# A language-model block with routed experts: the last two sequences computed densely by expert pairs

## The chip, the cores and the metric

The kernel runs on one core of one Trainium2 chip. The time is what the device takes for one execution, in microseconds. Below, TensorE, Vector (VectorE), ScalarE, GpSimd and SyncE are the core's engines; in the profile they are PE (PEld for its weight loads), DVE, ACT, POOL and SP. SyncE and GpSimd issue transfers, which the core's 16 DMA engines carry out.

## The reference, cut to what matters

32 sequences of 512 tokens. Each token's n-grams (2, 3, 4) are hashed to rows of three tables, projected, passed through an attention without softmax, and then through a layer of 64 experts of which 6 are used per token, beside a shared expert. The last stage:

```python
scores = xf @ w_gate.T
top_vals, top_idx = jax.lax.top_k(scores, TOP_K)          # 6 of 64
expert_weights = jax.nn.softmax(top_vals, axis=-1)
comb = jnp.zeros(scores.shape).at[arange(T)[:, None], top_idx].set(expert_weights)
x1 = jax.nn.silu(jnp.einsum('td,eid->tei', xf, w1))       # 64 experts, inner 64, width 128
x3 = jnp.einsum('td,eid->tei', xf, w3)
y = jnp.einsum('tei,eid->ted', x1 * x3, w2)
routed = jnp.einsum('ted,te->td', y, comb)
shared = jax.nn.silu(xf @ w_sg.T) * (xf @ w_su.T) @ w_sd.T
return routed + shared
```

As written each token meets all 64 experts, and `comb` is zero for 58 of them. Everything is float32.

## The kernel before

The program is five streams of instructions, one for each engine, that meet at semaphores. All streams walk through the same 52 rounds (and three empty ones) of 8 slots each. In round t they do:

- **First half of sequence t** (hash rows gathered by GpSimd, projection, attention) and **second half of sequence t - 1** (norm, router, shared expert, ranking of the tokens by expert). After the second half the sum so far is written to `out` (`res`), to be read back later.
- **Send (dispatch) of sequence t - 2**: GpSimd scatters each of the 512 tokens' rows to 6 places in `x_dram`, sorted by expert: 4 chunks of 128 tokens x 6 = 24 indirect DMAs (line 496).
- **Quads**: sequences are taken in groups, `GROUPS = (4, 8, 8, 8, 4)`. Of a group, `x_dram` holds blocks of 128 rows that belong to one expert; a quad is 4 blocks. The groups have 40, 64, 64, 64 and 40 quads. A quad is loaded by SyncE (`x_rows`, and each block's weights `w_exp`: 1 + 4 DMAs, `load_quad`), transposed by TensorE (907), copied by ScalarE (541), raised by TensorE (1042), gated by ScalarE (545) and Vector (876), lowered by TensorE (1052), copied out (555) and stored to `y_dram` by SyncE (415, `store_quad`). A quad's three steps on TensorE are spread over three ticks; SyncE loads a quad two ticks ahead.
- **Combine (fetch) of one earlier sequence**, once all quads of its group are stored: GpSimd gathers 24 tiles `y_got` (507), and in the next round Vector adds them, weighted, in four chunks of 6 additions to `acc` (867, `add_up`), in slots 1, 3, 5 and 7. `y_got` has 8 buffers, so GpSimd can be two sequences ahead of Vector, no more.

The function `rounds()` fixes which quads and which combine fall into which round: 6 quads without a combine, 11 with one, 5 from round 34 on. In rounds 34 to 45 each round has 5 quads and one fetch; in rounds 46 to 51 fetches alone. Order within a stream is the written order; an engine waits at an instruction until its semaphores allow it, and all behind it waits too.

Of the kernel before, what the change touches and what calls it, by code (L numbers as in the profile page):

```python
# [28 lines left out]

GROUPS = (4, 8, 8, 8, 4)
# [13 lines left out]
X_RING, W_RING, Y_RING = 3, 4, 4  # L47
LAYOUTS = 2
# [5 lines left out]
def quads_in(t, fetches):  # L54

    if t >= SEQS + 2:
        return 5
    return 11 if fetches else 6


def rounds():

    dispatch, quads, combine = [], [], []
    next_q, next_c = 0, 0
    done_q = [0, 0]
    t = 0
    while next_c < SEQS:
        d = [t - 2] if 0 <= t - 2 < SEQS else []
        c = []
        if next_c < SEQS and done_q[-1] >= QUAD0[GROUP_OF[next_c] + 1]:  # L70
# [10 lines left out]
        next_c += len(c)  # L81
        dispatch.append(d)
        quads.append(q)
        combine.append(c)
        t += 1
    return dispatch, quads, combine


def build(nc, x, emb, proj_t, rows, basis_t, coeff_t, wg_t, sg_t, su_t, sd_t, experts, x_dram, y_dram, out):
    ctx = ExitStack()  # L90
    with ctx:
# [56 lines left out]
        xn2_t = sb("xn2_t", [P, SEQ_LEN])  # L148
        s_gate_t = sb("s_gate_t", [P, SHARED, SEQ_LEN])
# [41 lines left out]
        idx = sb("idx", [P, SEQS, CHUNKS, TOP_K], U32)  # L191
        weight = sb("weight", [P, SEQS, CHUNKS, TOP_K])
# [30 lines left out]
        tmp_f = early[:, base + 4 * W:base + 7 * W].rearrange("p (a t) -> p a t", a=3)  # L223
        id_f = h1[:, 0:NGRAMS, :]
# [82 lines left out]

        block = ctx.enter_context(nc.Block())

        dispatch, quads, combine = rounds()  # L310
# [3 lines left out]
        combine += [[]] * 3  # L314
        last_quad = QUAD0[-1] - 1
# [28 lines left out]
        def slot_ticks(t, slot):  # L344
            n = len(tick_plan[t])
            return tick_plan[t][n * slot // SLOTS:n * (slot + 1) // SLOTS]

# [17 lines left out]
        def _(sp):  # L365
# [50 lines left out]

            loaded = 0
            for t in range(ROUNDS):
# [5 lines left out]
                for slot in range(SLOTS):  # L424
                    for q, u, y in slot_ticks(t, slot):
                        if q is not None and q + 2 == loaded and q + 2 <= here[-1]:
                            load_quad(q + 2)
                            loaded = q + 3
                        if y is not None:
                            store_quad(y)  # L430
                    if slot == 0:
# [23 lines left out]
            for b in range(ACC_RING):  # L455
                sp.wait_ge(s_out[b], 16 * (SEQS // ACC_RING))
# [76 lines left out]
        def _(act):  # L533
# [23 lines left out]

            act.wait_ge(s_ident, 3)
            for t in range(ROUNDS):
                a, b = t, t - 1  # L560
                for slot in range(SLOTS):
# [18 lines left out]
                    if 0 <= b < SEQS:  # L580
                        if slot == 1:
                            act.wait_ge(s_xn2t_ps, b + 1)
                            act.activation(xn2_t[:, :], ps_d[:, :], ACT.Copy).then_inc(s_xn2t, 1)
# [4 lines left out]
                        if slot == 4:  # L588
                            act.wait_ge(s_shift, b + 1)
                            act.activation(expo[:, :, :], expo[:, :, :], ACT.Exp).then_inc(s_exp, 1)  # L590
                    for q, u, y in slot_ticks(t, slot):
# [8 lines left out]
        def _(dve):  # L600
# [134 lines left out]
            def second_half(s, slot):  # L735
# [27 lines left out]
                if slot == 5:  # L763
# [4 lines left out]
                    dve.memset(seen16[:, 0, :], 0.0)  # L768
                    for c in range(CHUNKS):
                        dve.drain()  # L770
                        last = dve.tensor_tensor(seen16[:, c + 1, :], seen16[:, c, :], mask16[:, c, :], ALU.add)
                    last.then_inc(s_mask, 1)
                    dve.wait_ge(s_exp, s + 1)
                    dve.tensor_tensor(struck[:, :, :], mask16[:, :, :], expo[:, :, :], ALU.mult)
# [5 lines left out]
                    dve.tensor_tensor(comb[:, s % RANK_RING, :, :], struck[:, :, :],  # L780
                                      inv_total[:, :, None].to_broadcast([P, CHUNKS, EXPERTS]), ALU.mult)
                if slot == 6:
# [90 lines left out]

            def raised(q):
# [3 lines left out]
            for t in range(ROUNDS):  # L878
                a, b = t, t - 1
                for slot in range(SLOTS):  # L880
# [13 lines left out]
                    if slot == SLOTS - 1 and 0 <= b < SEQS:  # L894
                        lay_out(b)
                    for q, u, y in slot_ticks(t, slot):
# [4 lines left out]
        def _(pe):  # L901
# [78 lines left out]
            def second_half(s, slot):  # L980
# [5 lines left out]
                if slot == 2:  # L986
                    pe.wait_ge(s_xn2t, s + 1)
                    if s:
                        pe.wait_ge(s_rank, s)
                        pe.wait_ge(s_laid, s)  # L990
                    if s == 0:
                        pe.wait_ge(s_shared, 64)
                    for c in range(CHUNKS):
                        last = pe.matmul(ps_e[:, c * EXPERTS:(c + 1) * EXPERTS], chunk(xn2_t, c), wg[:, :],
                                         start=True, stop=True)
                    last.then_inc(s_route_ps, 1)
                if slot in (2, 4):
# [3 lines left out]
                    pe.matmul(ps_d[:, :], chunk(sg, m), xn2_t[:, :], start=True, stop=True).then_inc(s_sgate_ps, 1)  # L1001
                if slot in (3, 4):
# [5 lines left out]
                    pe.matmul(ps_e[:, :], chunk(su, m), xn2_t[:, :], start=True, stop=True).then_inc(s_slin_ps, 1)  # L1008
# [7 lines left out]
                if slot == 6:  # L1016
# [38 lines left out]

            for t in range(ROUNDS):
                a, b = t, t - 1
                for slot in range(SLOTS):
                    if a < SEQS:
                        first_half(a, slot)  # L1060
                    if 0 <= b < SEQS:
                        second_half(b, slot)
                    for q, u, y in slot_ticks(t, slot):
# [42 lines left out]
```

## Time and profile before

| | |
|---|---|
| median of 3 runs | 2513.81 us (2510.96 to 2514.78) |
| the profiled execution | 2510.8 us, span 2509.1 us |
| TensorE clock granted, mean | 0.764 of full |
| busy: TensorE, Vector, ScalarE, GpSimd | 59%, 55%, 28%, 74% |
| bytes moved | 490.53 MB, mean 195 GB/s |

The span is the time from the first to the last instruction; the profiled execution's own time lies 1.7 us above it. A busy share is a mean over all stages. In the last 200 us TensorE and ScalarE have nothing to do.

### The profile page before, as it was taken

To read this page: it belongs to the slowest core of one execution; us is meant where nothing else is said; L and a number is where in the kernel's file an instruction comes from. 1 tells how busy PE (TensorE), PEld (TensorE's weight loads), DVE (VectorE), ACT (ScalarE), POOL (GpSimd) and SP (SyncE) were. 2 spreads that over 40 slices of the span, in tenths; PEclk is the share of its full clock that TensorE was granted. 3 is DMA by queue.
4 is the path that set the end of the run, shared out by engine and by line. 5 is a ranking of instruction groups with operands and counts; after the bars stand their busy time and mean duration, and the time that the engine had idled before them with its cause. 6 is when DMAs were issued, how large, how long until landed. Compare 5 with 4: busy or idle time off the path is not lost.

```text
span 2509.1 us, 42864 instructions
## 1 busy us (share of the span) xinstructions
PE 1468.5 (59%) x11377; PEld 1165.2 (46%) x11377; DVE 1375.7 (55%) x6253; ACT 704.7 (28%) x1474; POOL 1850.6 (74%) x1940
## 2 busy tenths in 40 slices
PE   4554567776666675777677777537566655554000
PEld 3443456555555554555565655436444434443000
DVE  5567666666665566666655666545653333333222
ACT  1111133333233332333333433213332222222000
POOL 6377777777677777777777777777777777777776
PEclk8777778888877877888888888768776776676555
DMA  6963346666537775665677878547788888887222
GB/s 239 381 248 137 97 121 190 176 181 181 152 114 222 229 207 170 194 180 174 189 229 229 248 228 238 164 122 234 210 250 256 249 246 241 239 248 206 69 71 62
DMA packets 570883, 490.53 MB, mean 195 GB/s; under 512 B 59793, under 2 KB 527506, under 8 KB 570642
## 3 DMA queue, kind: packets, MB, share of 16 engines
q1 hardware_dynamic: 509202, 361.85, 47.6%
q0 software_dynamic: 61440, 125.95, 17.6%
q8 instruction: 92, 1.51, 0.3%
q14 instruction: 149, 1.22, 0.2%
HBM read 298.81 MB, written 188.74 MB: 194 GB/s over the span
## 4 chain that ended last, share of the span: by engine, by line
POOL 44%; PE 18%; issue 17%; DVE 16%; DVEq 3%; DMA 1%; ACT 0%; POOLq 0%; SPq 0%
POOL y_got L507 28%; POOL x_dram L496 12%; POOL gath L483 4%; PE ps_b L945 3%; PE ps_u L1042 2%; PE ps_e L1008 2%; DVE xn L701 2%; PE ps_y L1052 1%; PE ps_a L970 1%; PE ps_x L907 1%; DVE stats L679 1%; PE ps_b L955 1%; DVE spent L855 1%; PE ps_a L907 1%; PE ps_b L977 1%
## 5 line engine op out<-in xcount | busy, mean ns | idle before, releaser
L496 POOL DMA_INDIRECT x_dram<-xn,idx x768 | 750.5, 977 | 290.6 <-issue 232.0
L507 POOL DMA_INDIRECT y_got<-y_dram,idx x768 | 728.4, 948 | 234.1 <-issue 233.5
L1042 PE MATMUL ps_u<-x_cols,w_exp 128*64 128x128 f32 x4352 | 388.7, 335 | 160.6 <-DVE hid L876 159.4
L867 DVE SCALAR_TENSOR_TENSOR acc<-y_got,weight,acc 128x128 f32<-128x128 f32 x768 | 270.8, 353 | 346.8 <-DMA y_got<-y_dram,idx 290.9
L483 POOL DMA_INDIRECT gath<-emb,ids x384 | 365.6, 952 | 118.2 <-issue 116.0
L1042 PEld LDWEIGHTS ps_u<-x_cols,w_exp 128*64 128x64 f32 x4352 | 308.1, 170 | 221.5 <-issue 212.6
L907 PE MATMUL ps_x<-ident,x_rows 128*128 128x128 f32 x1088 | 209.9, 326 | 280.3 <-DMA x_rows<-x_dram 279.7
L907 PEld LDWEIGHTS ps_x<-ident,x_rows 128*128 128x128 f32 x1088 | 152.3, 168 | 348.5 <-DMA x_rows<-x_dram 305.3
L541 ACT ACTIVATE x_cols<-ps_x 128x512 f32<-128x512 f32 x272 | 162.1, 596 | 415.6 <-PE ps_x L907 377.7
L876 DVE TENSOR_TENSOR hid<-gated,ps_u 128x256 f32<-128x256 f32 x272 | 113.6, 418 | 300.3 <-ACT gated L545 299.4
L1052 PE MATMUL ps_y<-w_exp,hid 64*128 64x128 f32 x2176 | 242.3, 352 | 0.8 <-ACT y_rows L555 0.8
L555 ACT ACTIVATE y_rows<-ps_y 128x256 f32<-128x256 f32 x544 | 179.0, 381 | 114.1 <-PE ps_y L1052 111.8
L1052 PEld LDWEIGHTS ps_y<-w_exp,hid 64*128 64x128 f32 x2176 | 181.1, 233 | 63.7 <-issue 62.6
L545 ACT ACTIVATE gated<-ps_u 128x256 f32<-128x256 f32 x272 | 104.5, 384 | 359.1 <-PE ps_u L1042 356.3
L855 DVE SCALAR_TENSOR_TENSOR spent<-place,comb 128x64 f16<-128x64 f32 x768 | 168.7, 282 | 0.0
L907 PE MATMUL ps_d<-ident,xn 128*128 128x128 f32 x128 | 32.8, 406 | 165.5 <-DVE xn L701 165.5
L748 DVE TENSOR_TENSOR s_hid_t<-s_gate_t,ps_e 128x512 f32<-128x512 f32 x64 | 43.9, 687 | 132.8 <-PE ps_e L1008 132.8
L945 PE MATMUL ps_b<-proj,emb_t 128*128 128x128 f32 x768 | 114.8, 317 | 1.8 <-DVE emb_t L709 1.8
L945 PEld LDWEIGHTS ps_b<-proj,emb_t 128*128 128x128 f32 x768 | 110.2, 231 | 6.3 <-issue 5.0
L970 PE MATMUL ps_a<-scores,xn 128*128 128x128 f32 x256 | 68.4, 360 | 73.3 <-DVE scores L729 73.3
L907 PEld LDWEIGHTS ps_d<-ident,xn 128*128 128x128 f32 x128 | 22.5, 208 | 171.5 <-DVE xn L701 171.2
L907 PE MATMUL ps_a<-ident,xn 128*128 128x128 f32 x128 | 35.0, 427 | 113.8 <-DVE xn L701 113.8
(165 smaller groups left out, 2191.5 us busy)
## 6 DMA issues: line engine op xcount, KB each, us to landing
w_exp<-experts SPq DMA_DIRECT2D x1088, 128.0 KB
x_rows<-x_dram SPq DMA_DIRECT2D x272, 256.0 KB
y_dram<-y_rows SPq DMA_DIRECT2D x272, 256.0 KB
x_dram<-y_rows SPq DMA_DIRECT2D x12, 4096.0 KB, 27.6
x_dram<-xn,idx POOLq DMA_INDIRECT x768
y_got<-y_dram,idx POOLq DMA_INDIRECT x768
out<-res SPq DMA_DIRECT2D x32, 256.0 KB, 4.0
acc<-out SPq DMA_DIRECT2D x32, 256.0 KB, 4.6
```

Of the source, the lines that this page charges most:

```text
L483: pool.indirect_dma_start(gath[:, s % 2, n, c, :], None, emb[n], bass.IndirectOffsetOnAxis(ap=ids[:, n, at:at + 1], axis=0)).then_inc(s_ga ...
L496: pool.indirect_dma_start(x_dram[g % BUFS], bass.IndirectOffsetOnAxis(ap=idx[:, s, c, k:k + 1], axis=0), xn2[:, s % XN_RING, c, :], None). ...
L507: pool.indirect_dma_start(y_got[:, r % YG_RING, k, :], None, y_dram[g % BUFS][0:QUADS[g] * QUAD * P, :], bass.IndirectOffsetOnAxis(ap=idx[ ...
L541: act.activation(x_cols[:, q % 2, :], ps_x[:, :], ACT.Copy).then_inc(s_xc, 1)
L555: act.activation(y_rows[:, q % Y_RING, h::2, :], ps_y[h][:, 0:PAIRS * P].rearrange("p (a d) -> p a d", a=PAIRS), ACT.Copy).then_inc(s_y, 1)
L855: dve.scalar_tensor_tensor(out=spent[:, c, k, :], in0=place[:, c, :], scalar=place8[:, c, k:k + 1], in1=comb[:, s % RANK_RING, c, :], op0= ...
L867: last = dve.scalar_tensor_tensor(out=part, in0=y_got[:, r % YG_RING, k, :], scalar=weight[:, s, c, k:k + 1], in1=part, op0=ALU.mult, op1= ...
L876: dve.tensor_tensor(hid[:, q % 2, :], gated[:, :], ps_u[:, PAIRS * P:2 * PAIRS * P], ALU.mult).then_inc(s_hid, 1)
L907: last = pe.transpose(chunk(dst, c), part, ident[:, :])
L945: last = pe.matmul(chunk(ps_b, c), emb_t[:, n, c * P:(c + 1) * P], proj[:, n, :], start=(n == 0), stop=(n == NGRAMS - 1))
L1042: last = pe.matmul(ps_u[above, at], w_exp[:, q % W_RING, j, half * INTER:(half + 1) * INTER], chunk(x_cols[:, q % 2, :], j), start=True, s ...
L1052: last = pe.matmul(chunk(ps_y[j % 2], j // 2), chunk(hid[above, q % 2, :], j // 2), w_exp[above, q % W_RING, j, P:2 * P], start=True, stop ...
```

## The change

Sequences 30 and 31 are no longer routed. `ROUTED` is 30, the groups are (4, 8, 8, 8, 2), and the last group has 28 quads instead of 40. For the two dense sequences there is no send, no fetch and no ranking. Their weights `comb` are transposed (TensorE and ScalarE, `comb_t`) and stored to DRAM as 64 rows (experts) of 512 tokens.

The dense work is 64 units, one for each of 32 expert pairs and each sequence. A unit: gate = pair's w1 times all 512 tokens (`ps_a`), Silu on ScalarE, linear = w3 (`ps_b`), product on Vector, times the weights of the pair, and w2 accumulated over all pairs in a bank of the sequence (`ps_d`, `ps_e`). A unit's last matmul is issued two steps later. The pair's weights (128 rows of 1536 bytes) come once per pair in `w_pair`, 4 buffers. The weights of the pair's two experts are spread: each of two rows of `comb_dram` is copied to 64 partitions of a `gath` buffer, 6 buffers. SyncE loads 4 units ahead. Units start in round 34: 2 a round beside quads, up to 9 a round afterwards, which makes 24 in rounds 34 to 45, 36 in 46 to 49, and 4 with the two ends in round 50. At the end each sequence's sum is transposed back, added to what `out` holds, and stored.

Quads come 5 a round from round 32 on (the limit of 11 now ends at `ROUTED + 2`). Sequences 12 to 19 are fetched in rounds 32 to 39 as before; round 40 has no combine, and the last quad of the fourth group (231), on whose store the fetch of sequence 20 waits, is the second quad of round 40. Before it was the fifth of round 37.

```diff
-GROUPS = (4, 8, 8, 8, 4)
+DENSE = 2
+ROUTED = SEQS - DENSE
+EXPERT_PAIRS = EXPERTS // 2
+BATCH = 2
+GROUPS = (4, 8, 8, 8, 2)
+PAIR_RING, SPREAD_RING, UNIT_LEAD = 4, 6, 4
+UNITS_BESIDE, UNITS_ALONE = 2, 9
...
-    if t >= SEQS + 2:
+    if t >= ROUTED + 2:
         return 5
...
+def unit_stream():
+    stream, ends = [], []
+    for first in range(0, DENSE, BATCH):
+        batch = range(first, min(first + BATCH, DENSE))
+        units = [("unit", d, p) for p in range(EXPERT_PAIRS) for d in batch]
+        stream += units[:2] + ends + units[2:]
+        ends = [("end", d, 0) for d in batch]
+    return stream + [("none", 0, 0)] * 2 + ends
...
+        u = []
+        if t >= SEQS + 2:
+            u = stream[next_u:next_u + (UNITS_BESIDE if q else UNITS_ALONE)]
...
+            def load_unit(n):
+                e = unit_of[n]
+                _, d, p = e
+                pair = pair_of(e)
...
+                if n == 0 or pair_of(unit_of[n - 1]) != pair:
+                    if pair >= PAIR_RING:
+                        sp.wait_ge(s_low_ps, units_through(pair - PAIR_RING))
+                    sp.dma_start(w_pair[:, pair % PAIR_RING, :], expert_pairs[p, :, :]).then_inc(s_w_pair[pair % PAIR_RING], 16)
...
+                if n >= SPREAD_RING:
+                    sp.wait_ge(s_weighed, n - SPREAD_RING + 1)
+                sp.dma_start(spread[:, n % SPREAD_RING, :],
+                             comb_dram[d, 2 * p:2 * p + 2, :][:, None, :].to_broadcast([2, INTER, SEQ_LEN])
+                             ).then_inc(s_spread[n % SPREAD_RING], 16)
...
+            def unit_gate(e):
+                n = unit_no[e]
+                act.wait_ge(s_gate_ps, n + 1)
...
+                act.activation(silu[:, n % 2, :], ps_a[:, :], ACT.Silu).then_inc(s_silu, 1)
...
+            def unit_hidden(e):
+                n = unit_no[e]
+                dve.wait_ge(s_silu, n + 1)
+                dve.wait_ge(s_lin_ps, n + 1)
+                dve.tensor_tensor(silu[:, n % 2, :], silu[:, n % 2, :], ps_b[:, :], ALU.mult).then_inc(s_product, 1)
+                dve.wait_ge(s_spread[n % SPREAD_RING], 16 * (n // SPREAD_RING + 1))
+                dve.drain()
+                dve.tensor_tensor(weighed[:, n % 2, :], silu[:, n % 2, :], spread[:, n % SPREAD_RING, :],
+                                  ALU.mult).then_inc(s_weighed, 1)
...
+            def unit_raise(i, e, low):
...
+                    else:
+                        pe.wait_ge(s_silu, n)
...
+                    pe.matmul(ps_a[:, :], w_pair[:, pair % PAIR_RING, 0:P], dense_x[:, e[1], :],
+                              start=True, stop=True).then_inc(s_gate_ps, 1)
+                if low[0] == "unit":
...
+                    pe.wait_ge(s_weighed, m + 1)
...
+                    pe.matmul((ps_d, ps_e)[d % BATCH][:, :], w_pair[:, pair_of(low) % PAIR_RING, 2 * P:3 * P], weighed[:, m % 2, :],
+                              start=(p == 0), stop=(p == EXPERT_PAIRS - 1)).then_inc(s_low_ps, 1)
+                if e[0] == "unit":
+                    if n:
+                        pe.wait_ge(s_product, n)
+                    pe.matmul(ps_b[:, :], w_pair[:, pair % PAIR_RING, P:2 * P], dense_x[:, e[1], :],
+                              start=True, stop=True).then_inc(s_lin_ps, 1)
```

In the built program the spread's transfer has the source pattern 2 x 64 (step 0) x 512 and the destination pattern 128 partitions x 1 x 512.

What moved, in the order of the instructions. GpSimd, the end of its stream, before (the names are those of the list above):

```order
L496 DMA x_dram<-xn,idx 32768x128 x24
L507 DMA y_got<-y_dram,idx 128x128 x24
L496 DMA x_dram<-xn,idx 32768x128 x24
L507 DMA y_got<-y_dram,idx 128x128 x24
L496 DMA x_dram<-xn,idx 32768x128 x24
L507 DMA y_got<-y_dram,idx 128x128 x456
```

And now:

```order
L611 DMA gath<-emb,ids 128x128 x12
L624 DMA x_dram<-xn,idx 32768x128 x24
L635 DMA y_got<-y_dram,idx 128x128 x24
L624 DMA x_dram<-xn,idx 32768x128 x24
L635 DMA y_got<-y_dram,idx 128x128 x456
```

The 48 sends of sequences 30 and 31 and the 48 fetches of two sequences, which stood between them, are gone; the 456 fetches at the end are 19 sequences before and now, but now start with sequence 11 and end with 29.

SyncE, slots 1 to 3 of a round beside quads, before:

```order
L405 DMA w_exp<-experts 128x256
L415 DMA y_dram<-y_rows 128x4x128
L454 DMA out<-acc 128x4x128
L396 DMA x_rows<-x_dram 128x4x128
L401 TENSOR_LOAD owner_row
L401 ISA x8
```

And now (`gath<-comb_dram` is the spread of a unit four ahead):

```order
L488 DMA w_exp<-experts 128x256
L498 DMA y_dram<-y_rows 128x4x128
L580 DMA out<-acc 128x4x128
L509 DMA w_pair<-expert_pairs 128x384
L514 DMA gath<-comb_dram 128x1x512
L479 DMA x_rows<-x_dram 128x4x128
L484 TENSOR_LOAD owner_row
L484 ISA x8
```

A pair's weights and a spread now stand in the same queue ahead of a quad's x load; a second spread stands in slot 7.

TensorE, in slot 3 of a round beside quads, where before only the quads' rows of 907, 1042 and 1052 follow each other, as in

```order
L907 MATMUL ps_x<-ident,x_rows 128x128 x4
L1042 MATMUL ps_u<-x_cols,w_exp 64x128 x8
L1052 MATMUL ps_y<-w_exp,hid 128x128 x4
L907 MATMUL ps_x<-ident,x_rows 128x128 x4
L1042 MATMUL ps_u<-x_cols,w_exp 64x128 x8
```

there now stands

```order
L1241 MATMUL ps_y<-w_exp,hid 128x128 x4
L1259 MATMUL ps_a<-dense_x,w_pair 128x512
L1267 MATMUL ps_d<-s_hid_t,w_pair 128x512
L1272 MATMUL ps_b<-dense_x,w_pair 128x512
L1087 MATMUL ps_x<-ident,x_rows 128x128 x4
L1231 MATMUL ps_u<-x_cols,w_exp 64x128 x8
```

The unit's three matmuls come ahead of the slot's quad; the middle one belongs to the unit two before.

## Rows read from the trace of the kernel before

**Rows 1.** The page: span; busy us, share of the span, instructions.
```profile
span 2509.1 us, 42864 instructions
...
PE 1468.5 (59%) x11377; PEld 1165.2 (46%) x11377; DVE 1375.7 (55%) x6253; ACT 704.7 (28%) x1474; POOL 1850.6 (74%) x1940
```
**Rows 2.** Groups of GpSimd: count, busy us, mean ns of one, idle before, releasers.
```profile
L496 POOL DMA_INDIRECT x_dram<-xn,idx x768 | 750.5, 977 | 290.6 <-issue 232.0 <-DVE idx L851 58.6
L507 POOL DMA_INDIRECT y_got<-y_dram,idx x768 | 728.4, 948 | 234.1 <-issue 233.5 <-DMA y_dram<-y_rows 0.3 <-DVE acc L867 0.3
```
**Rows 3.** Last sends and fetches: count, min/median/max ns, first and last start.
```profile
L496 POOL DMA_INDIRECT x_dram<-xn,idx x48: 965/969/1222, 1837.9 to 1928.9; - x48
...
L507 POOL DMA_INDIRECT y_got<-y_dram,idx x480: 940/944/1174, 1869.2 to 2500.0; - x160
```
**Rows 4.** Waits from 1970 to 2290: us in total, times, longest.
```profile
PE ps_x L907 <- DMA x_rows<-x_dram: 140.7, 49, 5.2
DVE acc L867 <- DMA y_got<-y_dram,idx: 101.2, 34, 5.6
```
**Rows 5.** Windows: length, busy us of each engine, clock, DMA share, GB/s.
```profile
1973.00:2003.00 30.00, 16.42 (x142) 12.66 (x140) 10.46 (x29) 8.17 (x20) 22.68 (x25) 0.73 0.86 244
2060.20:2091.40 31.20, 17.58 (x141) 13.71 (x141) 11.15 (x31) 8.20 (x20) 23.58 (x26) 0.66 0.86 238
...
2331.00:2361.00 30.00, 0.00 (x0) 0.00 (x0) 8.73 (x26) 0.00 (x0) 22.71 (x24) 0.50 0.26 70
```
**Rows 6.** SyncE in order of time, round 38: start us, length, what.
```profile
2057.16 0.37 SPq L396 DMA_DIRECT2D x_rows<-x_dram  x1
...
2061.44 0.43 SPq L396 DMA_DIRECT2D x_rows<-x_dram  x1
...
2082.05 0.93 SPq L415 DMA_DIRECT2D y_dram<-y_rows  x2
```
**Rows 7.** TensorE in order of time, same round; in brackets the idle time before.
```profile
2060.16 1.11 PE L907 MATMUL ps_x<-ident,x_rows 128*128 128x128 f32 x4 [4.28 <-DMA x_rows<-x_dram]
2061.21 1.98 PE L1042 MATMUL ps_u<-x_cols,w_exp 128*64 128x128 f32 x16
...
2066.07 1.09 PE L1042 MATMUL ps_u<-x_cols,w_exp 128*64 128x128 f32 x16
```
**Rows 8.** DMA from 1970 to 2290: packets, MB, share of 16 engines; issues with landing.
```profile
q1 hardware_dynamic: 97429, 61.26, 64.6%
q0 software_dynamic: 8163, 16.74, 21.1%
...
out<-acc SPq DMA_DIRECT2D x11, 256.0 KB, 4.2
```
**Rows 9.** The end of the span, in order of time.
```profile
2500.00 0.94 POOL L507 DMA_INDIRECT y_got<-y_dram,idx  x1 [0.30 <-issue]
2502.59 2.48 DVE L867 SCALAR_TENSOR_TENSOR acc<-y_got,weight,acc 128x128 f32<-128x128 f32 x6 [5.05 <-DMA y_got<-y_dram,idx]
```
**Rows 10.** TensorE in order of time: one 512-column matmul and what follows.
```profile
1845.45 1.02 PE L1008 MATMUL ps_e<-xn_t,su 128*128 128x512 f32 x2
1846.31 0.60 PE L907 MATMUL ps_x<-ident,x_rows 128*128 128x128 f32 x4
```
**Rows 11.** Groups of the whole span, as in rows 2.
```profile
L867 DVE SCALAR_TENSOR_TENSOR acc<-y_got,weight,acc 128x128 f32<-128x128 f32 x768 | 270.8, 353 | 346.8 <-DMA y_got<-y_dram,idx 290.9 <-issue 4.8
...
L748 DVE TENSOR_TENSOR s_hid_t<-s_gate_t,ps_e 128x512 f32<-128x512 f32 x64 | 43.9, 687 | 132.8 <-PE ps_e L1008 132.8
...
L587 ACT ACTIVATE s_gate_t<-ps_d 128x512 f32<-128x512 f32 x64 | 38.2, 597 | 165.7 <-PE ps_d L1001 165.7
```
**Rows 12.** DMA from 35 to 60, while `x_dram` is zeroed, as in rows 8.
```profile
q1 hardware_dynamic: 2157, 8.70, 89.4%
```
**Rows 13.** DMA of the whole span: packets by size; issues with KB each.
```profile
DMA packets 570883, 490.53 MB, mean 195 GB/s; under 512 B 59793, under 2 KB 527506, under 8 KB 570642
...
xi<-x SPq DMA_DIRECT2D x1, 1.0 KB
xi<-x SPq DMA_DIRECT2D x1, 0.5 KB
row<-rows SPq DMA_DIRECT2D x1, 0.5 KB
```

More of the change, by code:

```diff
@@ L84, in rounds, with build @@
         combine.append(c)
+        units.append(u)
         t += 1
-    return dispatch, quads, combine
-def build(nc, x, emb, proj_t, rows, basis_t, coeff_t, wg_t, sg_t, su_t, sd_t, experts, x_dram, y_dram, out):
+    return dispatch, quads, combine, units
+def build(nc, x, emb, proj_t, rows, basis_t, coeff_t, wg_t, sg_t, su_t, sd_t, experts, expert_pairs, x_dram, y_dram, comb_dram, out):
     ctx = ExitStack()
@@ L314, in build @@
         combine += [[]] * 3
+        units += [[]] * 3
         last_quad = QUAD0[-1] - 1
@@ L346, in slot_ticks, with slot_units, units_to, ends_to @@
             return tick_plan[t][n * slot // SLOTS:n * (slot + 1) // SLOTS]
+        stream = unit_stream()
+        unit_no = {}
+        for e in stream:
+            if e[0] == "unit":
+                unit_no[e] = len(unit_no)
+        unit_of = list(unit_no)
+        position0 = [sum(len(units[k]) for k in range(t)) for t in range(ROUNDS)]
+        def slot_units(t, slot):
+            n = len(units[t])
+            at = range(position0[t] + n * slot // SLOTS, position0[t] + n * (slot + 1) // SLOTS)
+            return [(i, stream[i], stream[i - 2] if i >= 2 else ("none", 0, 0)) for i in at]
+        def units_to(i):
+            return sum(1 for e in stream[:i] if e[0] == "unit")
+        def ends_to(i):
+            return sum(1 for e in stream[:i] if e[0] == "end")
+        def pair_of(e):
+            return e[1] // BATCH * EXPERT_PAIRS + e[2]
+        def units_through(pair):
+            return sum(1 for e in unit_of if pair_of(e) <= pair)
+        def xt_of(s):
+            return xn2_t[:, :] if s < ROUTED else dense_x[:, s - ROUTED, :]
         def sent_all(engine, g):
@@ L424, in _ @@
                 for slot in range(SLOTS):
+                    if t == SEQS + 1 and slot == SLOTS - 1:
+                        for n in range(UNIT_LEAD):
+                            load_unit(n)
+                    for i, e, _ in slot_units(t, slot):
+                        if e[0] == "unit" and unit_no[e] + UNIT_LEAD < len(unit_of):
+                            load_unit(unit_no[e] + UNIT_LEAD)
+                        if e[0] == "unit" and e[2] == EXPERT_PAIRS - PAIR_RING:
+                            dense_back(e[1])
+                        if e[0] == "end":
+                            dense_store(e[1])
                     for q, u, y in slot_ticks(t, slot):
@@ L893, in _ @@
                             add_up(s, slot // 2)
-                    if slot == SLOTS - 1 and 0 <= b < SEQS:
+                    if slot == SLOTS - 1 and 0 <= b < ROUTED:
                         lay_out(b)
+                    for _, e, low in slot_units(t, slot):
+                        if e[0] == "unit":
+                            unit_hidden(e)
+                        if e[0] == "end":
+                            dense_sum(e[1])
                     for q, u, y in slot_ticks(t, slot):
@@ L1015, in second_half @@
                     last.then_inc(s_sdown_ps, 1)
-                if slot == 6:
+                if slot == 6 and s >= ROUTED:
+                    pe.wait_ge(s_shid, SHARED * (s + 1))
+                    pe.wait_ge(s_comb, s - ROUTED + 1)
+                    for c in range(CHUNKS):
+                        last = pe.transpose(chunk(ps_e, c)[0:EXPERTS, :], comb[:, s % RANK_RING, c, :], ident[:, :])
+                    last.then_inc(s_combt_ps, 1)
+                if slot == 6 and s < ROUTED:
                     if s == 0:
```

153 lines of the change are left out of this document (128 added, 25 removed).

## The prediction, made before the changed kernel had run

> **What bounds the kernel now.** I read the page first. GpSimd is busy for 1850.6 us of the 2509.1 us span, 74%, more than any other engine [rows 1]. Its groups of instructions show 768 sends and 768 fetches, and the idle time before them is almost wholly "issue", about 0.305 us each [rows 2]. So one send costs 0.977 + 0.305 = 1.28 us and one fetch 0.948 + 0.305 = 1.25 us of GpSimd's time, back to back. The only true wait is 58.6 us on `idx`. Then I asked for the first and last of each kind in the last 670 us. The sends of sequences 30 and 31 lie between 1837.9 and 1929.9, with one sequence's fetches between them, and from 1869.2 to 2500.0 there are 480 fetches [rows 3]; with 24 fetches 30.0 us of GpSimd's time, a sequence is one beat. The rounds from 34 on follow that beat. Vector waits 101.2 us in 320 for `y_got` and TensorE 140.7 us for `x_rows` [rows 4], and TensorE is busy only some 17 us of a 30 us round [rows 5].
>
> Close behind GpSimd stand SyncE and the DMA engines. At the start of round 38 SyncE issues two x loads 4.3 us apart (2057.16, 2061.44), and TensorE turns the first at 2060.16, 3.0 us after its issue, having waited 4.28 us for it [rows 6, 7]: the quads run just in time. The 16 DMA engines are 86% busy at 238 to 244 GB/s [rows 5]: 64.6% is the hardware queue and 21.1% the software queue [rows 8]. In a round with fetches alone they are busy 26% [rows 5].
>
> **The change part by part.** Up to round 31 the order is the old one, with one more drain per sequence on Vector; I take it at nothing, since GpSimd hides it, and 0 to 1 us.
>
> *Removed on GpSimd:* 48 sends and 48 fetches, 48 x 1.28 + 48 x 1.25 = 121.6 us. The fetches of sequence 12 then start at 1837.9. If nothing else held GpSimd, 18 sequences would end at 1837.9 + 18 x 30.0 = 2378, and with the 8.1 us from the last fetch to the end of the span (2500.00 + 0.94 to 2509.1 [rows 1, 9]) the span would be 2386.
>
> *Removed elsewhere:* twelve quads (72 SyncE DMAs), and five quads a round instead of eleven in rounds 32 and 33. The last adds end 4.1 us after the last fetch (2500.94, 2505.07 [rows 9]), and some microsecond more where the DMA engines are full; so sequence 12's end at about 1867.9 + 5 = 1873. There round 34 and the units start.
>
> *Moved:* quad 231, the last that sequence 20's fetch needs, now falls into round 40, second of five ticks. In the old round 38 the like-placed store is the second of the two y stores from 2082.05 on [rows 6], while that round's fetches end at about 1930 + 5 x 24 x 1.25 = 2080. Landing adds some 4 us (4.2 for the store of `out` [rows 8]), so GpSimd waits 5 to 7 us: 2393 instead of 2386. Every microsecond by which rounds 34 to 40 grow is added to that wait.
>
> *Added, engines:* 64 units. TensorE: three 512-column matmuls. At 2.4 GHz one takes 1.02 us and the next instruction starts 0.86 us after it (1845.45, 1846.31 [rows 10]), at 1.2 GHz twice that: 2.6 to 5.2 us a unit. ScalarE: one Silu, 0.60 us [rows 11]. Vector: 0.69 for the product from a bank [rows 11]. The product of two SBUF tiles of that width has no row; it lies between 0.35 (128 columns, the adds' instruction) and 0.69, and I take 0.69, as its width is that of the latter: 1.4 to 1.5 with the drain. In rounds 34 to 45 two units add 5 to 10 us to TensorE's 17, and 3 to Vector's 10.5, both in time now idle [rows 5]. Three more SyncE DMAs cost 1.0 to 1.5 us of issue (0.37 for an x load [rows 6]). So for the engines the rounds still fit 30 us. Nine units in a later round: 9 x 2.75 for TensorE, and each of four add chunks (2.5 us of Vector) delays the next product by 1.6, together 31 us at full clock, 46 at half.
>
> *Added, transfers:* this term decides. A pair's weights are 196,608 bytes in 128 rows, 12 KB an engine, 0.5 us. A spread is 262,144 bytes, and its source has the outer dimension 2 (two expert rows, each repeated 64 times), its destination 128. How many of the 16 engines serve it, no row shows directly. Bounds: 16, as for full tiles, is 0.68 us on each; on 2 engines it is 131,072 bytes on each. At the rate of the large zero-writes (8.70 MB for 89.4% of 16 engines x 25 us, 24.3 KB/us [rows 12]) that is 5.4 us, at the mean rate of the late rounds (61.26 MB for 64.6% of 16 x 320 us, 18.5 KB/us [rows 8]) 7.1. On one engine it would be double.
>
> The trace speaks of the number indirectly. There are 59,793 packets under 512 B [rows 13]. Take away 1,920 software DMAs x 16 completions (30,720) and the small data rows (127 + 127 of the `xi` edges, 128 of `wg`, 5 x 128 of `owner_row`: 1,022): 28,051 are left. 272 x 6 + 32 x 3 + 12 + 5 + 11 = 1,756 hardware DMAs at 16 completions would make 28,096. Exactly 45 = 3 x 15 are missing, which fits three DMAs that ran on one engine each: the two `xi` edges with 127 rows and the single `row` [rows 13]. So the number of engines follows from the pattern's outer size, and 127 rows got 1, not 15 or 16. With outer sizes 2 and 128 the common divisor is 2. I take 2 engines and 6.1 us, between the two rates.
>
> The Trainium skill ("DMA: Bandwidth & Descriptors", why a DMA increments its semaphore by 16) says that the engine count is the largest one up to 16 that divides the slowest dimension other than 1 of both patterns; its quick table says an outer dimension under 16 confines the whole DMA to that many engines. By that rule the spread uses two; the packet count above agrees with it for outer size 127, and no run here yet shows it for 2.
>
> *Rounds 34 to 45 on those two engines:* 0.646 x 30 = 19.4 us for quads and accumulators, 0.211 x 30 = 6.3 for fetches, 0.5 for weights, 2 x 6.1 = 12.2 for spreads: 38.4 us a round (37.0 to 40.4) instead of 30. A quad's loads stand in the same SyncE queue behind the spread and finish only when their slowest engine has, so there is no hiding. Twelve rounds and about 6 us of flush: 1873 + 12 x 38.4 + 6 = 2340. Sequence 20's fetch waits until round 40 is far enough, about 1873 + 6 x 38.4 + 30 = 2133, 55 us late; from then on GpSimd is paced by the adds of two sequences before.
>
> *Rounds 46 on:* of 64 spreads 4 were sent before round 34 and 24 in it to 45; 36 are left. 36 x 6.1 + 18 x 0.5 + four rounds of fetches and accumulators (4 x (6.3 + 1.3)) = 259 us (234 to 295). The last units, the two ends, the last sequence's adds (10 us) and its store (4) take 24: 2340 + 259 + 24 = 2623, rounded 2625. The profiled execution took 2510.8 for a span of 2509.1, and the median of the runs is 3.0 above that execution, so 2625 becomes **2630 us**, 116 slower. This case's own range: 1873 + 444 + 0 + 234 + 24 = 2575 to 1873 + 485 + 6 + 295 + 24 = 2683, so 2580 to 2690.
>
> **The rivals.**
>
> *A: the spread uses 16 engines (faster).* Then its 0.68 us makes 1.4 a round, 0.86 x 30 + 0.5 + 1.4 = 27.7 of 30 [rows 5]: it fits. GpSimd ends at 2385 + 8 = 2393. The units: rounds 34 to 40 follow the fetches to 2083, five more rounds of 28 to 31 us and the flush give 2239, four rounds of 31 us 2363, round 50 with four units and the ends 24, the last adds and store 15: 2402. The later is 2402, or 2407 as a time; 2390 to 2440. For it: every large transfer of the trace has 128 rows outside and nothing shows a split at 2; a destination of 128 partitions could decide alone. Against it: the three single-engine transfers. It decides from four engines on: at four a spread is 3.05 us, and 60 spreads x 3.05 less make 2625 - 183 = 2442; equality with before lies at 4.2 us a spread.
>
> *B: sixteen engines, but the clock of TensorE stays at 1.2 GHz in the units.* The granted clock of rounds now is 0.66 to 0.73 [rows 5]; at half clock the unit stage is 4 x 46 instead of 4 x 31, and the rounds before stretch from 30 to 33 and let GpSimd wait 21 us more. 1873 + 12 x 33 + 6 + 184 + 36 + 10 = 2505: no change. For it: TensorE works at 1.2 GHz after waits of some 4 us, as before 2060.16, where 16 matmuls took 1.98 us and not the 1.09 of 2066.07 [rows 7]. Against it: a unit never leaves TensorE idle for over 2 us. [...]
>
> *C: the two engines, but their load is hidden in part,* because they catch up while GpSimd waits, or because 2 KB rows move faster than 24.3 KB/us. At 5.0 us a spread it is 2625 - 66 = 2559. It is the lower edge of the forecast and no case with another sign.
>
> **How the numbers follow.** Forecast with C 0.66, A 0.30, B 0.04 (half of it within, a quarter on either side). Within 0.2% (5 us) is what a measurement of this kernel can't tell from no change. Slower: 0.66 + 0.01 = 0.67; same 0.02; faster 0.31. The two cases lie far apart and the second holds 3 in 10, so a range for 8 in 10 must reach into it: 2394 (leaving out the lower quarter of A) to 2700.
>
> **What would show it.** Right: the spreads' median landing 10 us or more beside a full tile's 3 to 5; rounds 34 to 45 of 37 to 40 us; GpSimd idle some 50 us or more before sequence 20's first fetch, released by y stores; in the unit stage TensorE waiting for Vector, Vector for the spread, about 6 to 7 us a unit with the mean DMA share under 40%. The first step is wrong if spreads land in 4 us and the unit stage runs at 3.4 us a unit; then A holds. The second is wrong if the spreads land late but the rounds stay at 30 us.

## The result, and the profile after

The changed kernel takes 2605.6 us (median of 4 runs, 2602.3 to 2608.4) beside 2513.6 before: ratio 1.0366, interval 1.0351 to 1.0382, slower. The forecast was 2630.

The page of the changed kernel, beside [rows 1] and [rows 13]:

```profile
PE 1619.0 (62%) x11435; PEld 1205.7 (46%) x11435; DVE 1419.4 (54%) x6161; ACT 724.2 (28%) x1494; POOL 1762.4 (68%) x1844
...
DMA packets 561315, 494.98 MB, mean 190 GB/s; under 512 B 57777, under 2 KB 511154, under 8 KB 561074
...
POOL 35%; PE 17%; DMA 14%; issue 14%; DVE 11%; SPq 5%; DVEq 2%; ACT 0%; POOLq 0%
```

The last row is the chain of waits by engine. DMA is in it with 14%; before it had 1%. The span is 2606.7 us. GpSimd's busy time fell by 88 us, as 96 instructions are gone. The packets under 512 B give the number of engines of a spread, by the count that the prediction made for before. 57,777, less 1,824 software DMAs x 16 and the same 1,022 small rows, leaves 27,571 completions. The program now has 1,782 hardware DMAs (260 x 6 for quads, 92 for `res` and `acc`, 28 at the head, for `x_dram` and for `owner_row`, 64 spreads, 32 pairs, 6 for the dense sequences' weights and sums), which at 16 each would be 28,512. Missing are 941 = 45 + 64 x 14, where 45 is what was missing before. **So each of the 64 spreads completes on 2 engines.**

The trace's records of single packets show it a second way. A spread is 128 packets of 2,048 bytes, and in the unit stage no other transfer has packets of that size. From 2360 to 2560 two of them are under way for 75% of the time, and more than two for 7%, mostly for under 10 ns where one follows another; on average it is 1.77. One packet takes 88 ns, so a spread occupies each of its two engines for 64 x 88 ns = 5.7 us.

Where the time went, in order. TensorE at the start of round 34 (start, length, what; idle time before it in brackets), then GpSimd at the first fetch of sequence 20:

```profile
1908.34 1.11 PE L1087 MATMUL ps_x<-ident,x_rows 128*128 128x128 f32 x4 [30.25 <-DMA x_rows<-x_dram]
```

```profile
2160.41 0.94 POOL L635 DMA_INDIRECT y_got<-y_dram,idx  x1 [62.11 <-DMA y_dram<-y_rows]
```

The four spreads sent at the end of round 33 stand before the quads' loads, and TensorE waits 30 us. The first quad of round 45 is transposed at 2314.5, so eleven rounds take 406.2 us, 36.9 each and not 30. GpSimd meanwhile waits 62 us, once, from 2098 to 2160, for the store of the quads. Windows of the changed kernel (columns as in [rows 5]): rounds 34 to 44, and 200 us of the unit stage.

```profile
1908.30:2314.50 406.20, 225.23 (x1669) 155.62 (x1669) 137.78 (x339) 102.41 (x242) 247.49 (x260) 0.75 0.78 216
2360.00:2560.00 200.00, 117.60 (x196) 46.78 (x194) 76.61 (x156) 19.63 (x33) 90.02 (x94) 0.79 0.32 100
```

Beside quads the 16 engines moved 216 GB/s, less than the 238 to 244 of [rows 5], though there was more to move. In the unit stage the mean DMA share is only 32%, and still TensorE and Vector wait for transfers. Two such waits of that stage (us in total, times, longest) and two landing times:

```profile
PE ps_a L1259 <- DMA w_pair<-expert_pairs: 78.2, 15, 9.6
DVE s_hid_t L1040 <- DMA gath<-comb_dram: 48.8, 21, 4.2
```

```profile
w_pair<-expert_pairs SPq DMA_DIRECT2D x16, 192.0 KB, 15.3
...
out<-acc SPq DMA_DIRECT2D x4, 256.0 KB, 16.4
```

In this stage what stands behind a spread in SyncE's queue lands late, whatever it is: the store of `out` took 4.2 us in [rows 8] and takes 16.4 here. Beside quads, with two spreads a round, it does not: from 1908 to 2314 the store takes 4.1 us and a pair's weights 4.3; only the read of `out` is later, 7.8 us for 4.8 before.

### The profile page after: what moved, and what is told of

The parts are those of the page before. It is cut to its first block, busy times and chain, and to the rows that moved or that the text cites. A ratio compares the mean times of both kernels' runs of the same rounds, so it can differ in the third digit from the quotient of the medians.

```text
span 2606.7 us, 42798 instructions
## 1 busy us (share of the span) xinstructions
PE 1619.0 (62%) x11435; PEld 1205.7 (46%) x11435; DVE 1419.4 (54%) x6161; ACT 724.2 (28%) x1494; POOL 1762.4 (68%) x1844
## 2 busy tenths in 40 slices
DMA packets 561315, 494.98 MB, mean 190 GB/s; under 512 B 57777, under 2 KB 511154, under 8 KB 561074
## 4 chain that ended last, share of the span: by engine, by line
POOL 35%; PE 17%; DMA 14%; issue 14%; DVE 11%; SPq 5%; DVEq 2%; ACT 0%; POOLq 0%
POOL x_dram L624 16%; POOL y_got L635 11%; POOL gath L611 7%; DMA x_rows<-x_dram 7%; DMA w_pair<-expert_pairs 3%; DMA gath<-comb_dram 3%; PE ps_u L1231 3%; PE ps_b L1125 2%; PE ps_x L1087 2%; PE ps_y L1241 2%; SPq L488 1%; PE ps_e L1190 1%; SPq L514 1%; PE ps_a L1259 1%; DVE xn L856 1%
## 5 line engine op out<-in xcount | busy, mean ns | idle before, releaser
L635 POOL DMA_INDIRECT y_got<-y_dram,idx x720 | 685.3, 952 | 392.6 <-issue 211.9
L624 POOL DMA_INDIRECT x_dram<-xn,idx x720 | 704.1, 978 | 278.0 <-issue 217.3
L1231 PE MATMUL ps_u<-x_cols,w_exp 128*64 128x128 f32 x4160 | 364.1, 330 | 150.5 <-DVE hid L1051 150.1
L1087 PE MATMUL ps_x<-ident,x_rows 128*128 128x128 f32 x1040 | 195.6, 320 | 320.4 <-DMA x_rows<-x_dram 320.3
L1231 PEld LDWEIGHTS ps_u<-x_cols,w_exp 128*64 128x64 f32 x4160 | 288.8, 167 | 206.7 <-issue 201.2
L1026 DVE SCALAR_TENSOR_TENSOR acc<-y_got,weight,acc 128x128 f32<-128x128 f32 x720 | 253.6, 352 | 141.7 <-DMA y_got<-y_dram,idx 82.8
L1241 PE MATMUL ps_y<-w_exp,hid 64*128 64x128 f32 x2080 | 223.9, 343 | 0.0
L1241 PEld LDWEIGHTS ps_y<-w_exp,hid 64*128 64x128 f32 x2080 | 166.9, 225 | 58.9 <-issue 58.8
L1014 DVE SCALAR_TENSOR_TENSOR spent<-place,comb 128x64 f16<-128x64 f32 x720 | 158.1, 280 | 0.0
L1259 PE MATMUL ps_a<-dense_x,w_pair 128*128 128x512 f32 x128 | 89.3, 786 | 89.6 <-DMA w_pair<-expert_pairs 89.6
```

Of the source, the lines that this page charges most:

```text
L624: pool.indirect_dma_start(x_dram[g % BUFS], bass.IndirectOffsetOnAxis(ap=idx[:, s, c, k:k + 1], axis=0), xn2[:, s % XN_RING, c, :], None). ...
L635: pool.indirect_dma_start(y_got[:, r % YG_RING, k, :], None, y_dram[g % BUFS][0:QUADS[g] * QUAD * P, :], bass.IndirectOffsetOnAxis(ap=idx[ ...
L1014: dve.scalar_tensor_tensor(out=spent[:, c, k, :], in0=place[:, c, :], scalar=place8[:, c, k:k + 1], in1=comb[:, s % RANK_RING, c, :], op0= ...
L1026: last = dve.scalar_tensor_tensor(out=part, in0=y_got[:, r % YG_RING, k, :], scalar=weight[:, s, c, k:k + 1], in1=part, op0=ALU.mult, op1= ...
L1087: last = pe.transpose(chunk(dst, c), part, ident[:, :])
L1231: last = pe.matmul(ps_u[above, at], w_exp[:, q % W_RING, j, half * INTER:(half + 1) * INTER], chunk(x_cols[:, q % 2, :], j), start=True, s ...
```

## The experiments

Each kernel stands beside its own runs of the kernel before (medians 2509.7 to 2513.6 us), and the ratio is taken to these. e2, e4, e5, e6, e7 and e10 ran twice, the others four or five times. e4, e5 and e10 leave out a part of the result of sequences 30 and 31.

| kernel | us | ratio to before, interval |
|---|---|---|
| changed kernel | 2605.6 | 1.0366 [1.0351, 1.0382] |
| e1: two transfers of 64 partitions | 2420.9 | 0.9638 [0.9622, 0.9654] |
| e2: weights twice in DRAM, outer size 4 | 2475.6 | 0.9855 [0.9835, 0.9875] |
| e3: weights eight times, outer size 16 | 2424.4 | 0.9645 [0.9629, 0.9661] |
| e4: no units | 2397.3 | 0.9543 [0.9524, 0.9562] |
| e5: only 6 spreads | 2431.8 | 0.9685 [0.9667, 0.9702] |
| e6: spreads issued by ScalarE | 2573.9 | 1.0251 [1.0232, 1.0269] |
| e7: no units beside quads | 2638.3 | 1.0507 [1.0488, 1.0526] |
| e8: e1, 6 quads in rounds 32 and 33 | 2419.5 | 0.9633 [0.9620, 0.9646] |
| e9: spreads two units ahead | 2598.3 | 1.0362 [1.0340, 1.0383] |
| e10: e1, second product reads a bank | 2419.8 | 0.9641 [0.9621, 0.9660] |
| e11: e1, spreads issued by ScalarE | 2410.2 | 0.9599 [0.9583, 0.9615] |

**e1, two transfers.**

```diff
-                sp.dma_start(spread[:, n % SPREAD_RING, :],
-                             comb_dram[d, 2 * p:2 * p + 2, :][:, None, :].to_broadcast([2, INTER, SEQ_LEN])
-                             ).then_inc(s_spread[n % SPREAD_RING], 16)
+                for h in range(2):
+                    sp.dma_start(spread[h * INTER:(h + 1) * INTER, n % SPREAD_RING, :],
+                                 comb_dram[d, 2 * p + h:2 * p + h + 1, :].to_broadcast([INTER, SEQ_LEN])
+                                 ).then_inc(s_spread[n % SPREAD_RING], 16)
```

(and Vector waits for 32 instead of 16.)

> The spread of a unit is two transfers of 64 partitions each instead of one of 128; each has 64 as the outer size of both patterns. Bytes, the 64-fold reading of the same two DRAM rows, order and buffers stay. Theory E (the outer size 2 puts a spread on two DMA engines): each spread now takes 0.7 us of 16 engines, rounds 34 to 45 fall from 39 us to 28 to 31, the unit stage from 6.2 us a unit to about 3.4, time 2407 us (2390 to 2440). Rival R (reading one DRAM row 64 times is what is slow, whatever the engines): nothing changes, 2590 us or more. Rival Q (the number of DMAs ahead of the quads' loads in SyncE's queue is what costs): 64 more DMAs, so slower than 2606.

2420.9 us, 185 us below the changed kernel, with the same bytes, the same 64-fold reads and 64 DMAs more. Rivals R and Q fall. A transfer of 64 partitions lands 3.4 us after its issue in the unit stage. GpSimd at sequence 20, and the windows of a stretch beside quads and of the unit stage:

```profile
2097.73 0.94 POOL L636 DMA_INDIRECT y_got<-y_dram,idx  x1 [16.31 <-DMA y_dram<-y_rows]
```

```profile
2140.00:2190.00 50.00, 33.23 (x264) 23.19 (x262) 21.63 (x53) 15.34 (x36) 38.01 (x40) 0.80 0.94 266
2265.00:2365.00 100.00, 90.70 (x203) 37.16 (x202) 77.55 (x160) 20.09 (x34) 76.84 (x77) 1.00 0.74 203
```

In the unit stage 34 units run in 100 us, 2.9 us each, with TensorE 91% busy and its clock granted in full. The profiled execution is the fastest of e1's four (2414.5 us, the others about 2421), so differences of a few us from its trace are not safe.

**e2 and e3, the number of engines as the one size changed.** The weights are stored 2 or 8 times (`COPIES`; the store to `comb_dram` and its size change with it), so that the source's outer dimension is 4 or 16:

```diff
-                             comb_dram[d, 2 * p:2 * p + 2, :][:, None, :].to_broadcast([2, INTER, SEQ_LEN])
+                             comb_dram[d, 2 * COPIES * p:2 * COPIES * (p + 1), :][:, None, :].to_broadcast([2 * COPIES, INTER // COPIES, SEQ_LEN])
```

> The weights stand in DRAM twice, so that one transfer spreads them with the outer size 4 (32 partitions for each row). Theory E: four engines, 65,536 bytes on each, 3.05 us a spread; by the sum, 60 spreads x 3.05 us less than 2606, so 2423 us (2405 to 2460), and 12 completions a spread fewer than 16. Rival R: each row read 32 times, half the cost per spread too, so by itself not told apart from E; rival Q: 2606, unchanged.

> The weights stand in DRAM eight times: outer size 16, one transfer a spread. Theory E: 16 engines, 0.7 us a spread, the same time as with two transfers of 64 partitions within 5 us (2390 to 2440), a bit less for 64 fewer SyncE DMAs. Rival R: each row read 8 times, faster than the two transfers of 64 by over 50 us. Rival Q: 2606.

The packets of e1, e2 and e3:

```profile
DMA packets 563235, 494.99 MB, mean 205 GB/s; under 512 B 59697, under 2 KB 513074, under 8 KB 562994
```
```profile
DMA packets 561571, 495.24 MB, mean 200 GB/s; under 512 B 57905, under 2 KB 511282, under 8 KB 561330
```
```profile
DMA packets 563107, 496.82 MB, mean 205 GB/s; under 512 B 58673, under 2 KB 512050, under 8 KB 562866
```

Against the changed kernel there are 1,920 more small packets in e1 (64 x 30: two transfers on 16 engines each), 128 more in e2 (64 x 2: four engines) and 896 more in e3 (64 x 14: sixteen). The spreads' packets under way at a time in the unit stage agree: 1.77 on average on two engines, 3.1 in e2 (mostly up to four), 4.8 in e3 and 5.0 in e1. The times follow: 2606 on two engines, 2476 on four, 2424 on sixteen. e3 is as fast as e1 (3.5 us apart, the intervals overlap), so eight reads of a row in place of 64 bring nothing.

e2 stayed 53 us above my 2423, outside the range. The sum took 60 x 3.05 = 183 us off, and 131 came off. Up to the first unit of round 46, 44 us went (2306.2 against 2350.3), where 24 spreads x 3.05 make 73; the rounds take 33.9 us. Over the 29.0 us of a round without units (e7, below) that is 4.9 us, more than half of the 7.9 on two engines. In the stage of 36 more spreads 87 us went, where the sum has 110: a unit takes 3.7 us, and e1's 2.9 is what remains even on sixteen engines.

**e4, the removal alone.** The stream of units is empty (`return []`), its first loads are gone, and the routed part of sequences 30 and 31 is missing from the result.

> The routed part as in the changed kernel, but no unit runs and no spread or pair is loaded: the routed experts' share of sequences 30 and 31 is left out of the output. It gives what the removal of 96 indirect DMAs is worth alone. Expected 2386 to 2393 of span, 2390 to 2400 us as time: GpSimd waits 5 to 7 us before sequence 20's first fetch and ends at 2385.

The time of 2397.3 is in the range; the span of the profiled execution, 2398.0, is 5 above the 2386 to 2393 given. GpSimd waits 3.7 us before sequence 20. So the units on 16 engines (e1) cost 24 us over nothing, on two 208.

**e5, only the first six spreads.** `load_unit` returns before the transfer from unit 6 on, and later units multiply by what lies in their buffer.

> The changed kernel with all units, but only the first 6 of the 64 spreads are loaded; later units multiply by what lies in their buffer, so the weights of sequences 30 and 31 are wrong from unit 6 on. It gives the cost of the spreads against that of the units' work. Theory E: what is left is the units' work on the engines and the pairs' weights; the time is that of the kernel with two transfers a spread (2421) less what 58 spreads cost on 16 engines: 2400 to 2420 us. If the units' matmuls and products had a large share in the 92 us of loss, it would stay above 2450.

It missed, at 2431.8, above e1 and above the range. The six spreads that are left are still of outer size 2, and four of them stand before round 34: its first quad turns at 1906.3, against 1885.1 in e1, and GpSimd waits 29.8 us at sequence 20. It shows that the units' work on the engines has little part in the loss, and it led me to the first four spreads: their 21 us here are the distance to e1.

**e6, another queue.** The same transfer, issued by ScalarE four units ahead.

```diff
-                sp.dma_start(spread[:, n % SPREAD_RING, :],
+                act.dma_start(spread[:, n % SPREAD_RING, :],
```

> The spread is the one transfer of outer size 2, as in the changed kernel, but issued by ScalarE, four units ahead at the same places, so that it stands in another hardware queue than the quads' and pairs' loads. Theory E in the form 'two engines are full': the engines' work stays, 38 to 40 us a round and 6.2 us a unit, 2590 to 2615 us. In the form 'the quads' loads stand behind the spread in SyncE's queue': the rounds fall to 30 to 33 us and only the unit stage stays slow, 2500 to 2540 us.

2573.9: 32 us better than from SyncE, between the two forms. Round 34 starts 10 us earlier (1898.5), rounds take 34.5 us instead of 36.9, and the units of the last stage the same 5.9 us. There ScalarE's own DMA instructions take only 0.5 us each. So the order in SyncE's queue holds a third of the excess over 30 us beside quads. The rest I put down to the two engines; this run does not take it apart.

In the unit stage the order was changed too: a pair's weights land after 5.6 us instead of 15.3. But ScalarE is now held by the transfers that it issues, the first four (15.4 us) and those of the unit stage, 6.3 us each, and TensorE waits for it (82.2 us in 2320 to 2520):

```profile
1869.14 15.37 ACTq L687 DMA_DIRECT2D gath<-comb_dram  x4
...
2399.92 5.18 ACTq L687 DMA_DIRECT2D gath<-comb_dram  x1
```
```profile
PE ps_a L1269 <- ACT s_gate_t L698: 82.2, 27, 9.0
```

The wait moved from one engine to another and the pace stayed. That fits two engines at work on the spreads as the limit of the stage (1.75 packets under way, as before), and it means that e6 is no clean test of the queue alone: in the unit stage another wait stands where the queue's was, and the 10 us at round 34 are what is left after ScalarE's own delay.

**e7, no units beside quads** (`UNITS_BESIDE = 0`).

> No units beside quads (0 instead of 2 a round), all 64 in the stage after them, one transfer of outer size 2 a spread. Theory E: rounds 34 to 45 fall to 30 us each, so they end 110 us earlier, near 2240, and sequence 20's fetch waits some 5 us instead of 62; the unit stage has 60 spreads to load at 6.2 to 6.4 us, 384 us, and then 24: 2240 + 384 + 24 = 2648, 2640 to 2665 us as time. If the cost came from the mixture with the quads, it would be faster than 2606.

2638.3, 2 us under the range. The rounds fall to 29.0 us and the 64 units take 5.84 us each, from 2253.8 to 2621.9. GpSimd waits 20.6 us before sequence 20 where I had said 5: the four first spreads still stand before round 34, which starts at 1907.0. A unit beside quads costs 3.9 us ((36.9 - 29.0) / 2), alone 5.84, though the packets of a spread take nearly the same time in both places (89 and 88 ns). So by this estimate a third of a spread is hidden beside quads.

**e8, quad 231 a round earlier.** Six quads in rounds 32 and 33, on top of e1.

> Two transfers of 64 partitions a spread, and 6 quads instead of 5 in rounds 32 and 33, so that quad 231 is the last of round 39 and the fetch of sequence 20 need not wait for round 40. With two transfers alone GpSimd waits 16 us there, and it ends the program. Expected: that wait falls to 0 to 4 us, 2408 us (2403 to 2416), the fastest of all. If the DMA engines, 92% busy, are the limit, the rounds grow and it stays at 2418 to 2424.

2419.5: nothing gained, as in the second case. Quad 231 is in round 39, but rounds 34 to 39 start 9 to 14 us later than in e1 for the two added quads, and the store is only issued in round 40, two ticks on; GpSimd waits 20.8 us. The DMA engines are 91% busy from 1885 to 2080, in e8 as in e1 (92%), and the two added quads push back what is behind them.

**e9, two units ahead** (`UNIT_LEAD = 2`).

> The changed kernel with spreads two units ahead instead of four; outer size 2 stays. In the changed kernel the four spreads sent at the end of round 33 stand before the quads' loads of round 34, whose first quad turns at 1908 us instead of 1885 with 16 engines. Theory E: two of them cost half, so round 34 starts 11 us earlier and the time is 2595 us (2590 to 2600), since in the unit stage the two engines work without a pause either way. If two units ahead do not keep them at work, units take more than 5.9 us and the time stays at 2606 or rises.

2598.3, 7 us below the changed kernel where 11 were expected; the two ratios to before are the same within their intervals (1.0362 and 1.0366), so a gain is not shown. The profiled executions are 11 us apart, and they tell where a gain arises and goes. Round 34 turns its first quad at 1892.7 in place of 1908.3, and at the first unit of round 46 the lead is 23 us (2327.3 against 2350.3). Then a unit takes 6.17 us instead of 5.90, and at the last unit 12.6 us of the lead are left (2567.9 against 2580.5). So the second case holds in part: a unit does take more than 5.9 us. Whether the two engines pause there is not shown, for their packets under way are the same (1.78 against 1.77).

**e10, the second product reads a bank.**

```diff
-                dve.tensor_tensor(weighed[:, n % 2, :], silu[:, n % 2, :], spread[:, n % SPREAD_RING, :],
+                dve.tensor_tensor(weighed[:, n % 2, :], silu[:, n % 2, :], ps_b[:, :],
```

> The kernel with two transfers a spread, but Vector's second product of a unit reads the bank of the linear part instead of the spread in SBUF (the weights of sequences 30 and 31 are left out), and the next linear matmul waits for it. Asked: whether Vector instructions with two SBUF inputs lengthen GpSimd's DMA instructions. With two transfers the fetches of the unit stage take 1005 ns on average (1051 beside such a product, 955 otherwise) against 947 without units. If the two SBUF inputs are the reason: 950 to 965 ns. If it is any Vector work or the full DMA engines: about 1000. Time 2410 to 2430 us.

GpSimd's fetches in 100 us of the unit stage (count, busy us, mean ns), in e1 and e10; in e4 80 of them took 947 ns:

```profile
L636 POOL DMA_INDIRECT y_got<-y_dram,idx x77 | 77.4, 1005 | 23.5 <-issue 23.2 <-DVE acc L1027 0.3
```
```profile
L636 POOL DMA_INDIRECT y_got<-y_dram,idx x81 | 76.8, 948 | 24.7 <-issue 24.4 <-DVE acc L1027 0.3
```

With the same kinds of matmuls and with the spreads still loaded, the 58 ns are gone when the product's second input is a bank. The units are slower too (31 in 100 us in place of 34, DMA share 0.69 for 0.74), but a tenth less work cannot take the whole difference away. The time stays at 2419.8. A unit takes 3.3 us, and at the end Vector is behind: GpSimd's last fetch starts at 2401.2, and Vector's adds run without a pause until 2416.2. In e1 they end 5 us after the start of the last fetch.

**e11, e1 from ScalarE's queue.**

> Two transfers of 64 partitions a spread, issued by ScalarE instead of SyncE. Against two transfers from SyncE (2421 us, GpSimd waits 16 us before sequence 20's fetch): 128 DMAs fewer ahead of the quads' loads, each 0.4 us or more of SyncE's time. If SyncE's issue time holds the rounds at 30.5 us, they shrink, the wait falls to about 8 us and the time to 2412 us (2405 to 2416); if the DMA engines (92% busy) hold them, 2418 to 2424.

2410.2 us, the fastest of those with the whole result, 4.0% below before and by the ratios about 10 us below e1. It is in the range that I gave to SyncE's issue time. Rounds take 30.4 us instead of 31.2, and GpSimd waits 13.2 us instead of 16.3, where I had said 8. That explains 3 of the 10 us; the two profiled executions are alike (2415.9 and 2414.5 us), so their traces cannot show the rest.

## Why the prediction was right, step by step

- **The number of engines.** Right, and the deciding step: 2, by the packets, by e1 and by the row 2, 4, 16. The Trainium skill ("DMA: Bandwidth & Descriptors", why a DMA increments its semaphore by 16) has the rule that a DMA runs on the largest number of engines up to 16 that divides both outer sizes. The completions agree for outer sizes of 2, 4 and 16 beside 128 partitions and of 64 beside 64: 2, 4, 16 and 16 engines.
- **GpSimd's part.** 121.6 us of instructions away; e4 moved the time by 114.7. The wait of 5 to 7 us at sequence 20 was 3.7 there.
- **The start of round 34** was mis-sized: the adds of round 33 end at 1877.7 (1873 predicted), and I had put the four spreads sent ahead at nothing, though I counted them. They cost 23 us (1908.3 against e1's 1885.1).
- **The cost of a spread** was 5.7 us on each of two engines, by the packets, where I took 6.1: inside my two bounds, nearer to the faster one.
- **Rounds 34 to 45:** 36.9 us in place of 38.4, a hair under the range of 37.0 to 40.4. With 5.7 the sum gives 37.6. 5 + 23 - 12 x 1.5 = +10, and the first unit of round 46 starts at 2350 (2340 predicted). The wait at sequence 20 was 62.1 for 55.
- **The unit stage:** 230 us to the gate of the last unit (2350.3 to 2580.5) where 259 stood and the range began at 234. With 5.7 the sum gives 245. The other 15 us are a fault of the sum, which adds the packet times of all queues on one engine. If all but the spreads is spread evenly over the 16 engines, these times come to 110% of the stage on each of the two (an estimate: (5.2 - 1.77) / 16 + 1.77 / 2), so they must overlap.
- **The total.** The tail took 26 us for 24. 2623 + 10 - 29 + 2 = 2606, the measured span, some 16 us under the predicted one. The other 8 of the 24 us lie outside the sum: I rounded up by 2 and set the median 5 us above the span, and it lies 1 us below the span of the profiled execution. That the forecast came so close is partly luck: 47 us too much for the spreads stand against 30 us too little elsewhere. With the start of round 34 right and the rest as it stood it would have been 2658, still in the case's range.
- **Queue order.** I had written that there is no hiding, as a quad's loads stand behind the spread in SyncE's queue. The queue is a part only (32 us, e6, with ScalarE's delay in it), and e7 shows that there is some hiding.
- **Rival A** is false for the kernel as changed, but its price is right: with the transfer cut in two the time is 2421, in its range of 2390 to 2440. **Rival B** falls: at 2.9 us a unit the granted clock of e1's unit stage is 1.00, 2.4 GHz. **Rival C** holds in kind: a third of a spread is hidden beside quads (e7), and a spread costs 5.7 us, not 5.0.
- **The signs named:** rounds of 37 us, the wait of 62 us released by y stores, units of 5.9 us, a DMA share of 32% came. The landing time of the spreads is not shown by the profile; that of what stands behind them is, 14 to 16 us. Of the two waits that I named, Vector for the spread came (48.8 us), and TensorE for Vector is 0.5 us in 200. TensorE waited for the pair's weights instead, queued behind two spreads (78.2 us), a wait that I had not foreseen.

## What to carry to other kernels

Before adding a DMA, look at the outermost dimension of both patterns, the broadcast source above all: an outer size of 2 put a transfer on 2 of 16 engines here, what stood behind it in the queue landed late, and the mean DMA share then looked low (32%), not high. Cut such a transfer so that the outer size is 16 or a multiple (e3, e1): the same change that lost 92 us then won 91. Whether it happened can be counted in a profile like this one: the completions missing from 16 for each DMA. In a stage with the DMA engines at 91%, work that was only moved forward brought nothing (e8).

## What the runs showed of the hardware that was not expected

- Vector's products of two SBUF tiles lengthen GpSimd's indirect DMA instructions: 1005 ns on average in e1's unit stage against 947 (e4) and 948 (e10). In e1 the 40 fetches that overlapped such a product took 1051 ns on average, up to 1412, the 36 others 955. The adds of before have two SBUF inputs too, but at 0.35 us each they cost little: 953 ns beside them, 944 otherwise.
- The engine that issues narrow transfers is itself held while they are outstanding. At round 34 the fourth spread alone takes SyncE 6.7 us to issue, and the y store and the x load behind it 6.1 and 3.1 us; in e1 four transfers take 2.5 us (start, length, what; the changed kernel, then e1):

```profile
1877.89 4.93 SPq L509 DMA_DIRECT2D w_pair<-expert_pairs  x1
1882.86 7.31 SPq L514 DMA_DIRECT2D gath<-comb_dram  x2
```
```profile
1876.14 2.47 SPq L515 DMA_DIRECT2D gath<-comb_dram  x4
```

  In the unit stage it never ends: from 2360 to 2560 SyncE spends 198 of 200 us inside 56 DMA instructions, 3.5 us each, whatever they load or store. In e1 95 of them take 47 of 100 us, 0.50 each. The changed kernel, then e1:

```profile
2411.95 6.80 SPq L514 DMA_DIRECT2D gath<-comb_dram  x2
```
```profile
2302.32 3.06 SPq L515 DMA_DIRECT2D gath<-comb_dram  x4
```

  In e6 the hold goes with the spreads: ScalarE spends 99% of the stage in issuing them, and SyncE's own DMA instructions take 0.37 us. Beside quads there is hardly any hold (0.52 us a DMA on SyncE, 0.42 before). No run here tells what in the engine or its queue holds it.
